# The first cross attention of a two-layer decoder, run as one pipeline over groups of four heads

**Trace summary.** One profiled execution on the slowest core, in us unless ns is written; L12 is line 12 of the kernel. 1 busy time (PEld: TensorE's weight loads), 2 busy tenths in 40 slices (PEclk: granted clock), 3 DMA queues, 4 the chain that ended last, 5 costly groups with the idle time before them and its releaser, 6 DMA issues. The chain is left out here.

```text
span 5286.3 us, 77514 instructions
## 1 busy us (share of the span) xinstructions
PE 4314.7 (82%) x26055; PEld 2894.4 (55%) x26055; DVE 3235.6 (61%) x6188; ACT 2605.7 (49%) x4743; POOL 722.1 (14%) x601
## 2 busy tenths in 40 slices
PE   7567877877877756940579999999999999999899
PEld 4333333333333344620247878777777778778744
DVE  4466666666666552234866666666666666666575
ACT  4346455455455421100246666666666666666400
POOL 0011011011001042033041111121212111110000
PEclk9778878878877878975689999999999999999899
DMA  0000000000000024743000000000000000000000
GB/s 22 19 7 8 1 8 8 1 7 8 4 5 4 31 114 136 210 133 118 0 25 1 7 7 1 13 1 14 1 13 1 14 1 13 1 1 1 7 0 16
DMA packets 92791, 129.75 MB, mean 25 GB/s; under 512 B 13848, under 2 KB 79680, under 8 KB 91072
## 3 DMA queue, kind: packets, MB, share of 16 engines
q1 hardware_dynamic: 83200, 99.79, 6.1%
q0 software_dynamic: 9216, 25.18, 1.4%
HBM read 91.90 MB, written 33.03 MB: 24 GB/s over the span
## 5 line engine op out<-in xcount | busy, mean ns | idle before, releaser
L2205 PE MATMUL xb_pS<-xb_qe,xb_eT 128*128 128x256 f32 x3328 | 847.2, 385 | 34.6 <-ACT xb_qe L2045 22.4
L2282 PEld LDWEIGHTS xb_pV<-xb_eK,xb_sc 128*128 128x128 f32 x6656 | 780.0, 192 | 54.8 <-issue 43.5
L2282 PE MATMUL xb_pV<-xb_eK,xb_sc 128*128 128x129 f32 x6656 | 781.4, 276 | 4.0 <-ACT xb_sc L2124 4.0
L2066 ACT ACTIVATE xb_sc<-xb_pS,xb_rk 128x256 f32<-128x256 f32 x1536 | 638.7, 473 | 209.9 <-PE xb_pS L2205 189.1
L2205 PEld LDWEIGHTS xb_pS<-xb_qe,xb_eT 128*128 128x128 f32 x3328 | 590.6, 192 | 152.0 <-issue 55.2
L898 ACT ACTIVATE xa_probs<-xa_pS 128x512 f32<-128x512 f32 x832 | 451.4, 595 | 267.4 <-PE xa_pS L1016 263.3
L2012 DVE TENSOR_TENSOR xb_sc<-xb_sc,xb_pM 128x1664 f32<-128x1664 f32 x256 | 471.7, 1884 | 106.2 <-PE xb_pM L2303 104.9
L2189 PE MATMUL xb_pS<-xbw_wk,xb_eT 128*128 128x512 f32 x832 | 419.2, 595 | 5.2 <-ACT xb_sq L2051 5.2
L2124 ACT ACTIVATE xb_sc<-xb_sc 128x1664 f32<-128x1664 f32 x256 | 407.7, 1593 | 29.7 <-DVE xb_sc L2012 29.6
L799 DVE TENSOR_REDUCE xa_mpart<-xa_pM 128x1 f32<-128x1024 f32 x256 | 313.5, 1225 | 170.7 <-PE xa_pM L997 160.0
L1937 DVE TENSOR_REDUCE xb_kss<-xb_sq 128x4 f32<-128x512 f32 x416 | 283.9, 684 | 212.9 <-ACT xb_sq L2051 202.9
(11 more groups left out here) (454 smaller groups left out, 6139.2 us busy)
## 6 DMA issues: line engine op xcount, KB each, us to landing
exp_wa<-in_moe_w13T SPq DMA_DIRECT2D x64, 352.0 KB, 3.3
expert_in<-route_zeros SPq DMA_DIRECT2D x4, 2048.0 KB, 14.2
exp_xs<-expert_in SPq DMA_DIRECT2D x64, 128.0 KB, 2.4
exp_wb<-in_moe_w2T SPq DMA_DIRECT2D x64, 128.0 KB, 2.2
expert_out<-exp_yo SPq DMA_DIRECT2D x64, 128.0 KB, 2.1
xb_eT<-in_ctxT SPq DMA_DIRECT2D x8, 800.5 KB, 4.4
xa_eT<-in_ctxT SPq DMA_DIRECT2D x24, 256.0 KB, 2.7
xb_eK<-in_ctx_rows SPq DMA_DIRECT2D x8, 768.0 KB
```

The costliest lines, as they stand in the source:

```text
L2066: ins = nc.scalar.activation(dst, src, ACT.Copy, scale=r)
L2205: last = pe.matmul(pS[:, at_, (kt % 2) * S:(kt % 2) * S + S], eT[:, epar, kt * P:kt * P + P], qe[:, par, :], start=True, stop=True)
L2282: last = pe.matmul(pV[:, t, 0:HD + 1], sc[:, sp_, kt, t * P:(t + 1) * P], eK[:, par, kt, 0:HD + 1], start=kt == 0, stop=kt == KT - 1)
```

**Starting point.**

- time, median of 3: 5288.71 us
- profiled execution, its own time: 5287.98 us
- its span: 5286.3 us
- TensorE (PE) busy: 4314.7 us, 82%
- VectorE (DVE) busy: 3235.6 us, 61%
- ScalarE (ACT) busy: 2605.7 us, 49%
- GpSimd (POOL) busy: 722.1 us, 14%
- this stage's exponentials, `xa_probs`: x832, 595 ns each, 451.4 us
- this stage's large maxima, `xa_mpart`: x256, 1225 ns each, 313.5 us

**Computes.**

```python
x = x + _L0_xattn_ref(_layernorm(x, axis=-1), ctx_1024, ...)

def _L0_xattn_ref(x, y, Wq, bq, Wk, bk, Wv, bv, Wkv_dca, bkv_dca, qn_w, qn_b, kn_w, kn_b, kn_dca_w, kn_dca_b, Wo, bo):
    ...
    kv_dca = (y_dca @ Wkv_dca + bkv_dca).reshape(b, DCA, 2, H, HD)
    k_dca = _ln(kv_dca[:, :, 0], kn_dca_w, kn_dca_b)
    v_dca = kv_dca[:, :, 1]
    q = _ln((x @ Wq + bq).reshape(b, s1, H, HD), qn_w, qn_b)
    kv = jnp.concatenate([y_main @ Wk + bk, y_main @ Wv + bv], axis=-1)
    kv = kv.reshape(b, s2, H, 2 * HD)
    k = _ln(kv[..., :HD], kn_w, kn_b)
    v = kv[..., HD:]
    ctx = _attn(qT, k.transpose(0, 2, 1, 3), v.transpose(0, 2, 1, 3))
    ctx_dca = _attn(qT, k_dca.transpose(0, 2, 1, 3), v_dca.transpose(0, 2, 1, 3))
    ctx = ctx + DCA_WEIGHT * ctx_dca
    return ctx @ Wo + bo
```

**Patch.** The loop now runs over steps of one group of four heads, 32 in all. In the step of a group TensorE and ScalarE do its scores, exponentials and values; the next group's maxima are found, the key columns of the group after that are turned, and the keys of the third next group are projected, normed and split, each at a fixed place among the 13 key tiles. One PSUM bank (`pT`) is shared in a fixed order by everything that is turned, by the last maxima, by the queries and by the output. GpSimd takes the whole norm of keys and queries after the sum of squares (a power of -0.5 in place of the steps on VectorE, over 13x4 columns a group); ScalarE takes the values out of PSUM, whose bias moves into the output's. The maxima of the last 49 keys and of the 16 extra ones are taken for four heads at once from `pT`. Each context tile is now loaded as weights four times an element, against 128 columns each time. Three groups' keys and the first maxima are made ahead of the first step.

```diff
...
+    CH = 4
+    NJ = (KT + CH - 1) // CH
+    NA = 8 * P
...
+    def events(b, g, more):
+        out = {} if first(b) and g == 0 else {0: "O"}
+        if more or g < 2:
+            out.update({i + 1: f"T{i}" for i in range(7)})
+        if more or g < 3:
+            out.update({8: "F0", 9: "F1", 11: "S"})
+        if g == 0:
+            out.update({} if first(b) else {10: "Y", 12: "W"})
+        elif more:
+            out.update({1: {10: "X", 12: "J"}, 2: {10: "C0", 12: "C1"}, 3: {10: "C2", 12: "C3"}}[g])
+        return [out[i] if i in out else None for i in range(KT)]
...
+        eT = s.sb("eT", [P, NK])
+        kk, kw, sqk, rest = (s.sb(n, [P, KT, G, HD]) for n in ("kk", "kw", "sqk", "rest"))
+        kv, kr, eps = s.sb("kv", [P, KT * G]), s.sb("kr", [P, KT * G]), s.sb("eps", [P, KT * G])
+        hm = s.sb("hm", [P, 32])
+        kst = s.sb("kst", [P, KT, G, ROWS], BF16)
         live, live_main, live_dca = s.sb("live", [P, 1]), s.sb("live_main", [P, 1]), s.sb("live_dca", [P, 1])
-        kT = s.sb("kT", [KR, H, NK], BF16)
-        va = s.sb("va", [P, KT + 1, H, PAD])
-        mpart = s.sb("mpart", [P, TB, G, 2])
+        kT = s.sb("kT", [KR, NGR, G, NK], BF16)
+        va = s.sb("va", [P, NGR, KT + 1, G, PAD])
...
+        pA, pB, pK = s.ps("pA", [P, 2, 512]), s.ps("pB", [P, 512]), s.ps("pK", [P, CH, G * 2 * HD])
+        pS, pY, pT = s.ps("pS", [P, 2, 512]), s.ps("pY", [P, 512]), s.ps("pT", [P, 512])
...
-                    for i in range(NC1):
-                        c = b * NC1 + i
-                        n, out, w = (CH, kst[i % 2], knw) if i < NCH else (1, kst_tail, tnw)
-                        fl = lambda a: a.rearrange("p n h d -> p (n h) d")
-                        pool.wait_ge(kk_ready, c + 1)
-                        nc.gpsimd.tensor_tensor(fl(kw[:, 0:n, :, :]), fl(kk[:, 0:n, :, :]), w[:, :].unsqueeze(1).to_broadcast([P, n * H, HD]),
-                                                ALU.mult).then_inc(kw_ready, 1)
-                        pool.wait_ge(k1_ready, 2 * c + 2)
-                        nc.gpsimd.tensor_tensor(fl(out[:, 0:n, :, 5 * HD:6 * HD]), fl(sq2[:, i % 2, 0:n, :, :]), fl(out[:, 0:n, :, 3 * HD:4 * HD]),
-                                                ALU.subtract).then_inc(k3_ready, 1)
-                    roots(b + 1)
...
+                def weigh(m):
+                    pool.wait_ge(k_taken, m * NJ + NJ)
+                    nc.gpsimd.tensor_tensor(kw[:, :, :, :], kk[:, :, :, :], w13[:, :, :].unsqueeze(2).to_broadcast([P, KT, G, HD]),
+                                            ALU.mult).then_inc(kw_ready, 1)
+                def norm_keys(m):
+                    pool.wait_ge(summed, m + 1)
+                    chain.link(nc.gpsimd.tensor_tensor(kv[:, :], kv[:, :], eps[:, :], ALU.add))
+                    chain.link(nc.gpsimd.tensor_tensor(kr[:, :], kv[:, :], k.minus_half[:, 0:KT * G], ALU.pow))
+                    pool.wait_ge(kw_ready, m + 1)
+                    chain.link(nc.gpsimd.tensor_tensor(fl(kw[:, :, :, :]), fl(kw[:, :, :, :]), bcast(kr[:, :], HD), ALU.mult))
+                    nc.gpsimd.tensor_tensor(kw[:, :, :, :], kw[:, :, :, :], b13[:, :, :].unsqueeze(2).to_broadcast([P, KT, G, HD]),
+                                            ALU.add).then_inc(z_ready, 1)
+                def third(m):
+                    pool.wait_ge(k2_ready, m + 1)
+                    nc.gpsimd.tensor_tensor(fl(kst[:, :, :, 5 * HD:6 * HD]), fl(rest[:, :, :, :]), fl(kst[:, :, :, 3 * HD:4 * HD]),
+                                            ALU.subtract).then_inc(k3_ready, 1)
...
+                def norm_queries(b):
+                    pool.wait_ge(q_summed, b + 1)
+                    z = q[:, :, :, :].rearrange("p t h d -> p (t h) d")
+                    chain.link(nc.gpsimd.tensor_tensor(z, z, qnw[:, :].unsqueeze(1).to_broadcast([P, TB * H, HD]), ALU.mult))
...
+                    chain.link(nc.gpsimd.tensor_tensor(qr[:, :, :], qv[:, :, :], h, ALU.pow))
+                    chain.link(nc.gpsimd.tensor_tensor(z, z, bcast(qr[:, :, :].rearrange("p t h -> p (t h)"), HD), ALU.mult))
+                    nc.gpsimd.tensor_tensor(z, z, qnb[:, :].unsqueeze(1).to_broadcast([P, TB * H, HD]), ALU.add).then_inc(q_ready, 1)
...
+                def steps(b, more):
+                    chain.restart()
+                    for g in range(NGR):
+                        m = b * NGR + (g + 3)
+                        if g == 1 and more:
+                            row_root(b + 1)
+                        if g == 2 and more:
+                            norm_queries(b + 1)
+                        if more or g < 1:
+                            weigh(m)
+                            norm_keys(m)
+                            third(m)
+                sequences(pool, steps)
...
+                def split_keys(m, before):
+                    dve.wait_ge(z_ready, m + 1)
+                    if not (isinstance(m, int) and m == 0):
+                        dve.wait_ge(k3_ready, m)
+                    dve.wait_ge(t_filled, before)
+                    z = fl(kw[:, :, :, :])
+                    part = lambda i: fl(kst[:, :, :, i * HD:(i + 1) * HD])
+                    nc.vector.tensor_copy(part(0), z).then_inc(k1_ready, 1)
+                    dve.wait_ge(k1_ready, m + 1)
+                    chain.link(nc.vector.tensor_tensor(fl(rest[:, :, :, :]), z, part(0), ALU.subtract))
+                    nc.vector.tensor_copy(part(3), fl(rest[:, :, :, :])).then_inc(k2_ready, 1)
+                    dve.wait_ge(k2_ready, m + 1)
+                    nc.vector.tensor_copy(part(4), part(3)).then_inc(k2_copied, 1)
...
+                def maximum(n, f):
+                    t, i = f // G, f % G
+                    dve.wait_ge(a_filled, n * FILLS + (f + 1))
+                    nc.vector.tensor_reduce(mpart[:, t, i, 0:1], pA[:, :, :].rearrange("p a n -> p (a n)"), AX.X, ALU.max).then_inc(a_free, 1)
+                    dve.wait_ge(b_filled, n * FILLS + (f + 1))
+                    nc.vector.tensor_reduce(mpart[:, t, i, 1:2], pB[:, :], AX.X, ALU.max).then_inc(b_free, 1)
+                def last_maxima(g, t, at):
+                    dve.wait_ge(t_filled, at)
+                    nc.vector.tensor_reduce(mpart[:, t, :, 2], pT[:, 0:G * LAST].rearrange("p (i n) -> p i n", i=G), AX.X, ALU.max)
+                    nc.vector.tensor_reduce(qst[:, t, g * G:(g + 1) * G, ROWS + 1], pT[:, 256:256 + G * DCA].rearrange("p (i n) -> p i n", i=G),
+                                            AX.X, ALU.max, negate=True).then_inc(t_drained, 1)
...
+                        for kt in range(KT):
+                            x = events(b, g, more)[kt]
+                            at = event(b, g, x, more) if x else None
+                            if x == "O":
+                                combine((g - 1) % NGR, at)
+                            if kt < NJ and (more or g < 1):
+                                take_keys(n + 3, (g + 3) % NGR, kt)
+                            if 1 <= kt <= FILLS and (more or g < 3):
+                                maximum(n + 1, kt - 1)
+                            if kt == NJ + 1 and (more or g < 1):
+                                sum_keys(n + 3)
+                            if x in ("F0", "F1"):
+                                last_maxima(gn, int(x[1]), at)
+                                if x == "F1":
+                                    shift(n + 1, gn, at)
+                            if x == "W":
+                                add(b - 1, at)
+                            if x == "J":
+                                take_queries(at)
+                            if x and x[0] == "C":
+                                query_columns(int(x[1]), at)
+                            if kt == 0 and g == 1 and more:
+                                rows(b + 1)
+                            if kt == 9 and g == 1 and more:
+                                row_norm(b + 1)
+                            if kt == 0 and g == 2 and more:
+                                sum_queries()
+                            if kt == 8 and g == 2 and more:
+                                split_queries(b + 1, 0, 12)
+                            if kt == 3 and g == 3 and more:
+                                split_queries(b + 1, 12, 16)
+                            if kt == 11 and (more or g < 1):
+                                split_keys(n + 3, event(b, g, "T6", more))
...
+                def key_columns(g, i, at):
+                    if i < 6:
+                        c, h = i // 2, 2 * (i % 2)
+                        columns(kT[0:ROWS, g, h:h + 2, c * CH * P:(c + 1) * CH * P], pTb[0:ROWS, :].rearrange("p (i n) -> p i n", i=2), at)
+                    else:
+                        columns(kT[0:ROWS, g, :, (KT - 1) * P:NK], pTb[0:ROWS, 0:G * P].rearrange("p (i n) -> p i n", i=G), at)
...
+                def project(m, g, j, landed):
+                    if not (isinstance(m, int) and m == 0 and j == 0):
```

(271 more changed lines are left out.)

543 lines of the change are left out of this document (197 added, 346 removed).

**Effect.** Run time stayed within half a per cent, up by 0.17%.

| | before | after |
|---|---|---|
| time, median of 17 runs each | 5289.46 us | 5298.26 us |
| ratio to before, 95% interval | | 1.0017 [1.001, 1.0025] |
| profiled execution's span | 5286.3 us | 5302.6 us |
| DVE busy, whole decoder | 3235.6 us | 3040.6 us |
| POOL busy, whole decoder | 722.1 us | 1204.6 us |

The forecast was 4990 us; the change gained nothing and cost some 9 us. Busy time by stretch after, which answers to the earlier trace rows: most of the way to the first scores, five elements in the loop, the last three groups.

The account below looks back on a forecast made before the run. TensorE was to bound each element at some 135 us, 148 with stalls; eight elements save 373 us, less about 75 us of exposed start, partly made up at the end, leaving some 300 us: 4990 us, range 4900 to 5120.

Parts of the forecast that it names:

- a tenth of stalls from the in-order steps: In each batch element's loop: stalls from in-order steps and the one shared bank lift some 135 us to 148 us.
- The sum: Per element on TensorE: 98.9 us of groups, about 5 for maxima, about 31 for keys, some 135 before stalls.
- a ring: Each of an element's 52 key tiles waits 4 us through shared bank, VectorE, ScalarE: about 5460 us; chance of slower 0.05.
- 75 us for the start: Ahead of the first step: three groups' keys, first maxima, small loads and constant rows exposed, partly made up by the last element.
- the busy times of the four engines: Per element: TensorE some 135 us, VectorE some 106, ScalarE 112; GpSimd 16 us a group, 26 with the queries' norm.
- the price of the power: In GpSimd's key norm: the power costs 159 ns a column, about 8.6 us for 52 columns.
- the worth of the overlap itself: In the loop: hiding both serial chains beside the groups cuts an element from 194.6 to 148 us, saving 373 us.

**Why the prediction was wrong.**

- **The main cause.** The work on keys and maxima was hidden beside the groups, as forecast, but the changed kernel put ScalarE's copy of the values out of PSUM between the exponentials of one key tile (128 keys, 13 tiles a group) and the next. That copy waits for VectorE's keys and TensorE's projection of the same tile, while TensorE waits for the exponentials behind the copy. With that copy one tile later, and nothing else changed, the kernel took 5061.6 us instead of 5298.3: 237 of the 308 us that separate the forecast from the measurement. An element fell from 191.2 to 157.1 us. With the copy given to VectorE, so that ScalarE had no part in it, the kernel took 5081.1 us.
- **The step that failed** is "a tenth of stalls from the in-order steps". The sum took TensorE as the bound (135 us busy, 13 for stalls, 148 an element). TensorE's busy time was 141.7 us, close enough, but the stalls were 50 us. Eight elements of 191.2 us are 346 us over the sum's eight of 148, more than the whole miss. The forecast had named a ring (each engine waiting for the next, round to the first) through the shared bank, of 4 us a tile for all 52 tiles, as the way to a loss. The ring that was there ran through the place of the copy in ScalarE's order, and only in tiles 1 to 4 of each group, at 3.7 to 6.6 us; the other tiles mostly took 1.5 to 3 us. Following ScalarE's queue for one tile would have shown it: ScalarE waits there for a product of TensorE that comes late in the tile, and TensorE waits for what ScalarE does next.
- **TensorE's clock went with it.** The five elements hold the same 6204 products on TensorE with the copy early and late; its busy time was 708.6 us at a granted clock of 0.91 and 641.1 us at 0.96. With the copy early TensorE waited for the exponentials 190 times ahead of scores, 173.1 us in all and up to 3.0 at once; with it late 115 times, 78.3 us. With it early there were stretches at the 1.2 GHz level, one of the two (the granted clock was 0.84 in the 21 us from 860.6), and in one of them eight products of the projection in the ring took 1.92 us instead of 1.05. So part of the gain, 67 of 171 us over five elements, is shorter busy time and the rest less idle time. It fits that the idle time lengthened the ring that made it; no run changed the clock alone.
- **GpSimd was not the bound.** The power of 52 columns took 8.67 us (8.6 forecast). With it replaced by a multiplication the kernel took 5269.7 us, 29 less, 4.1 us an element. Some 3.2 us of that lie in the one tile where TensorE waits for the queries' columns: with the power in, GpSimd's last passes over the keys fell on VectorE's split of the queries and held it up (the lines are in the last section).
- **The start was longer than forecast, the end shorter.** The sum had 75 us for the start, of which the last element was to make up a part. The root of the first layer norm came at 282.0 us against 255.2 before, behind more small loads and constant rows, and from there the first scores came at 390.2 us, 108 us later, at a granted clock of 0.53, where the kernel before had begun its keys 23 us after its root. That is 112 us, 37 over. But from the first scores to the last addition (1848.9 us) it took 1458.7 us, 71 less than eight elements of 191.2, as the last element makes new keys in its first group alone (its last three groups took 80 us). Net 41 us, 34 under the sum: 346 less 34 is the miss of 308, within a few us. With the copy one tile later the two were 110 and 40 us, net 69, close to the 75.
- **What is left** in the kernel with the later copy is the element again: 157.1 us, 9 over the forecast, which in eight elements makes the 72 us between 5061.6 and 4990. TensorE was busy 128.2 us of it, 7 less than forecast, and idle for 29, more than twice the 13. One tile an element, the first after the loop's return, took 9.4 to 10.0 us where it took 3.9 in the other groups, and 6.1 and 6.6 us at the loop's start and end. Part of the idle time there, 1.10 us on ScalarE and 1.66 us on TensorE in one case, is put down to issue, to no wait on another engine. The Trainium skill, Runtime: NRT & Kernel Launch, section Instruction fetch mechanics, says that a taken branch to a target outside the current window makes the engine fetch it before it goes on; the place agrees, but no run here took the loop away. The queries' tile took 7.2 us where 2 to 3 were usual.
- **What held:** the busy times of the four engines, within about a tenth, the price of the power, and the worth of the overlap itself, once the exponentials did not stand behind the copy (0.9571 of the time before).

**What to carry to other kernels.**

When a pipeline is put on engines that work in order, walk each engine's queue through one step and write down for every instruction what it waits for. Look for an instruction that waits for work which another engine issues late in the same step, while that engine's next step waits for what stands behind the instruction: that closes a ring, whatever the busy shares say. Put the copy of a side task behind the next piece of the main task, not ahead of it; here one step later cost nothing, as its PSUM bank was not needed sooner. In the profile such a ring showed as three engines each idle, each with another of the three as releaser.

**What the runs showed of the hardware.**

GpSimd held VectorE up in the changed kernel. The lines are from the split of the queries into bf16 terms on VectorE, beside the last passes of a group's key norm on GpSimd, and TensorE's turning of the queries, which waits for both the split and a free bank:

```profile
894.76 0.36 DVE L831 TENSOR_TENSOR xa_qst<-xa_sqq,xa_qst 128x192 bf16<-128x192 f32 x1
895.04 1.86 DVE L833 COPY xa_qst<-xa_qst 128x192 bf16<-128x192 bf16 x3
895.11 1.60 POOL L706 TENSOR_TENSOR xa_kw<-xa_kw,xa_kr 128x832 f32<-128x832 f32 x1
896.79 1.94 POOL L707 TENSOR_TENSOR xa_kw<-xa_kw,xa_b 128x832 f32<-128x832 f32 x1
896.82 2.12 DVE L831 TENSOR_TENSOR xa_qst<-xa_sqq,xa_qst 128x192 bf16<-128x192 f32 x1
...
899.84 1.08 PE L1121 MATMUL xa_pT<-keep_ident_bf,xa_qst 128*96 128x128 bf16 x8 [5.04 <-DVE xa_qst L885]
```

With GpSimd's power left out its passes came earlier (to 880.2 us), and the same work ran alone:

```profile
884.85 0.44 DVE L833 COPY xa_qst<-xa_qst 128x192 bf16<-128x192 bf16 x3
885.21 0.35 DVE L831 TENSOR_TENSOR xa_qst<-xa_sqq,xa_qst 128x192 bf16<-128x192 f32 x1
...
886.46 0.64 PE L1121 MATMUL xa_pT<-keep_ident_bf,xa_qst 128*96 128x128 bf16 x8 [1.84 <-DVE xa_qst L885]
```

The same subtraction took 0.36 us, and then 2.12 us, when it began 0.03 us after one of GpSimd's and ended at 898.94, 0.2 us behind it (898.73); three copies took 1.86 us instead of 0.44. The Trainium skill, SBUF — State Buffer, section SBUF: two separate sides, tells of one port pair shared by the two engines, which a VectorE operation with two SBUF inputs or an operation of GpSimd's holds for its whole length while the other waits; the trace agrees. GpSimd's passes kept their length (1.60 and 1.95 us with the power left out). VectorE's busy time over five elements was 507.2 us with the collision and 490.1 without, 3.4 us an element, and TensorE waited 5.04 us and 1.84 us: this is most of the 4.1 us an element that leaving the power out brought. A large maximum, which reads PSUM, took 1.23 us beside such a pass, and 1.22 elsewhere.

The granted clock was lower where TensorE idled more: with the same products it was 0.91 with the copy early and 0.96 with it late, and their busy time over five elements 67 us shorter.
